# Attention in a fused block: scores as two 128 by 128 blocks and a 64 by 64 corner, two transposes, three ScalarE copies

**Profile.** One profiled execution on the slowest core, in us unless ns is written; L12 is line 12 of the kernel. 1 busy time (PEld: TensorE's weight loads), 2 busy tenths in 40 slices (PEclk: granted clock), 3 DMA queues, 4 the chain that ended last, 5 costly groups with the idle time before them and its releaser, 6 DMA issues.

```text
span 1369.5 us, 26474 instructions
## 1 busy us (share of the span) xinstructions
PE 1316.1 (96%) x8206; PEld 1166.5 (85%) x8207; DVE 983.6 (72%) x3030; ACT 996.5 (73%) x2697; POOL 887.3 (65%) x743
## 2 busy tenths in 40 slices
PE   3889999999999999999999999999999999999997
PEld 2468899878989898989898989898989898989996
DVE  7788677566677677767776777677767776777676
ACT  4655788787777777777777777777777777777775
POOL 1468766367766766676667666766686668667763
PEclk9899999999999999999999999999999999999999
DMA  9633777821002000100010001000100010001000
GB/s 328 230 102 107 220 220 215 175 97 46 16 1 62 21 12 1 63 20 13 1 62 24 9 1 62 24 9 1 62 24 9 1 63 28 5 5 55 20 1 32
DMA packets 54574, 83.87 MB, mean 61 GB/s; under 512 B 5552, under 2 KB 40496, under 8 KB 54448
## 3 DMA queue, kind: packets, MB, share of 16 engines
q1 hardware_dynamic: 44080, 57.10, 12.9%
q0 software_dynamic: 6912, 18.88, 5.6%
q10 hardware_dynamic: 3456, 6.29, 1.4%
HBM read 55.00 MB, written 27.26 MB: 60 GB/s over the span
## 4 chain that ended last, share of the span: by engine, by line
PE 82%; DVE 8%; DMA 3%; issue 3%; POOL 2%; ACT 2%; POOLq 0%; ACTq 0%; SPq 0%; DVEq 0%
PE bank L1110 54%; PE bank L1369 6%; PE bank L1348 6%; PE bank L1295 6%; PE bank L1370 4%; PE bank L1294 4%; DMA xs<-xn_rows,slot_cur 3%; POOL xs L472 2%; DVE oht L924 1%; DVE ohp L923 1%; DVE stats L778 1%; DVE xT L840 1%; PE bank L1247 0%; DMA xg<-in_x 0%; ACT xn L579 0%
## 5 line engine op out<-in xcount | busy, mean ns | idle before, releaser
L497 POOL TENSOR_TENSOR rot<-rot,keep 128x512 f32<-128x512 f32 x256 | 332.6, 1299 | 317.5 <-ACT rot L709 317.1
L502 POOL TENSOR_TENSOR qk<-qcos,rot 128x512 f32<-128x512 f32 x256 | 328.4, 1283 | 41.1 <-DVE qcos L1008 4.7
L1110 PE MATMUL bank<-xb,wqkv_hi 128*128 128x512 f32 x1024 | 342.9, 416 | 0.0
L1025 DVE TENSOR_SCALAR p<-p,rsum 128x128 f32<-128x128 f32 (+1 forms) x512 | 276.9, 580 | 9.0
L1016 DVE CUSTOM_DVE_ANT_0 p<-bank,keep 128x128 f32<-128x128 f32 (+1 forms) x512 | 146.0, 322 | 161.5 <-PE bank L1295 161.2
L1110 PE MATMUL bank<-wo_hi,ao 128*128 128x256 f32 x1024 | 244.9, 302 | 0.9 <-DVE ao L1066 0.9
L708 ACT COPY rot<-bank 64x512 f32<-64x512 f32 x256 | 149.1, 582 | 97.6 <-PE bank L1110 96.8
L718 ACT ACTIVATE p<-p,nmax 128x128 f32<-128x128 f32 (+1 forms) x512 | 216.2, 427 | 0.7 <-DVE nmax L1016 0.4
L1110 PE MATMUL bank<-xb,wqkv_lo 128*128 128x512 f32 x512 | 201.2, 393 | 0.0
L749 ACT CAST ao<-bank 128x256 fp32r<-128x256 f32 x256 | 95.2, 372 | 126.8 <-PE bank L1370 122.3
L1008 DVE TENSOR_TENSOR qcos<-bank,keep 128x512 f32<-128x512 f32 x256 | 175.7, 686 | 4.6 <-ACT rot L709 4.2
(11 more groups left out here) (168 smaller groups left out, 2784.2 us busy)
## 6 DMA issues: line engine op xcount, KB each, us to landing
slot_rows<-yc SPq DMA_DIRECT2D x80, 128.0 KB
ffn_stage<-in_we ACTq DMA_DIRECT2D x24, 256.0 KB, 3.5
qkv_stage<-in_wqkv SPq DMA_DIRECT2D x18, 256.0 KB
xg<-in_x SPq DMA_DIRECT2D x8, 512.0 KB, 8.4
xn_rows<-xn SPq DMA_DIRECT2D x8, 512.0 KB, 5.4
xT_groups<-xT_raw SPq DMA_DIRECT2D x8, 512.0 KB, 4.1
shared_rows<-ysh SPq DMA_DIRECT2D x8, 512.0 KB, 4.2
xb_raw<-xT_groups SPq DMA_DIRECT2D x8, 512.0 KB, 5.8
```

The source lines that it names most:

```text
L497: nc.gpsimd.tensor_tensor(rot, rot, sin, ALU.mult).then_inc(s["d_sin"], 1)
L502: nc.gpsimd.tensor_tensor(m["qk"][head_par][par][:, :], m["qcos"][par][:, :], m["rot"][par][:, :], ALU.add).then_inc(s["d_rope"], 1)
L1025: last = ts(m["p"][par][:, cols], m["p"][par][:, cols], m["rsum"][par][:, k:k + 1], None, ALU.mult)
L1110: last = mm(dst, w[a], v[b], start=start and i == 0, stop=stop and i == 2, skip_group_check=shared_bank)
```

**Starting point.**

| what | value |
| --- | --- |
| median of 3 runs | 1369.36 us (1366.87 to 1370.74) |
| profiled execution, its own time | 1371.45 us |
| its span, first to last instruction | 1369.5 us |
| PE busy | 1316.1 us (96%), 8206 matmuls |
| ACT busy | 996.5 us (73%) |
| DVE busy | 983.6 us (72%) |
| POOL busy | 887.3 us (65%) |
| chain that ended last, by engine | PE 82%, DVE 8%, DMA 3%, issue 3%, POOL 2%, ACT 2% |
| mean granted TensorE clock | 0.993 |

**Task.**

```python
xn = layernorm(x)                                   # x: 16 sequences x 256 tokens x 256
q, k, v = split(xn @ w_qkv.T)                       # 16 heads of 128
q, k = rope(q), rope(k)
scores = q @ k.T / sqrt(128)                        # per sequence and head, 256 x 256
valid = (j > i - 64) & (j <= i)                     # causal window of 64 keys
att = softmax(where(valid, scores, -inf))
s = (att @ v) @ w_o.T
g = silu(moe_ffn(xn))                               # 16 experts, top 2, and a shared one
x = x + s * g
```

**Modification.** The second block of scores shrinks from 192 to 128 keys, and the 64 by 64 corner that falls away (queries 128 to 191, keys 64 to 127) is computed by a third matmul into the rows 0 to 63, columns 192 to 255, of the bank: the place where the first block is masked anyway for the second. The probabilities fill 256 columns, which two transposes turn. Three ScalarE copies part the turned blocks into a `pT` of 320 columns, of which two 64 by 64 blocks are zeroed once. The values' copy of an odd unit moves to the following even unit, behind the exponentials; only that of the units 7, 15, 23 and 31 stays. Two splits of the next group's input and the second weights' copy move one unit later. TensorE's product with the values has 192 and 128 columns, as before.

```diff
@@ -65,8 +65,9 @@
 V_OUT = [("wv", 0), ("wo", 0), ("wo", 1), ("wv", 1), ("wv", 2), ("wo", 2), ("wo", 3)]
 V_OUT_STAGE = [0, 1, 2, 3, 2, 3, 2]
 V_OUT_FIRST = 2
-V_OUT_UNIT = [0, 1, 3, 4, 6]
-SPLIT_UNITS = (9, 11)
+V_OUT_UNIT = [0, 2, 3, 4, 6]
+SPLIT_UNITS = (10, 12)
+QB = 64
 W_ALL = QKV_PIECES + len(V_OUT)
 QUARTER = 2 * NT // 4
 LAST = NG - 2
@@ -82,7 +83,7 @@
 
 KEEP = {}
 at = 0
-for _n, _w in (("ident", P), ("cos", SEQ), ("sin", SEQ), ("mask", 320)):
+for _n, _w in (("ident", P), ("cos", SEQ), ("sin", SEQ), ("mask", 2 * P)):
     KEEP[_n] = (at, at + _w)
     at += _w
 KEEP_W = at
@@ -240,8 +241,8 @@
             m["rot"] = [sb(d, f"rot{i}", [P, GT]) for i in range(2)]
             m["qcos"] = [sb(d, f"qcos{i}", [P, GT]) for i in range(2)]
             m["qk"] = [[sb(d, f"qk{i}{k}", [P, GT]) for k in range(2)] for i in range(2)]
-            m["p"] = [sb(d, f"p{i}", [P, 384]) for i in range(2)]
-            m["pT"] = [sb(d, f"pT{i}", [P, 384]) for i in range(2)]
+            m["p"] = [sb(d, f"p{i}", [P, 2 * P]) for i in range(2)]
+            m["pT"] = [sb(d, f"pT{i}", [P, 5 * QB]) for i in range(2)]
             m["ao"] = [sb(d, f"ao{i}", [P, 2, SEQ], F32R) for i in range(2)]
             m["nmax"] = [sb(d, f"nmax{i}", [P, 2]) for i in range(2)]
             m["psum_"] = [sb(d, f"psum_{i}", [P, 2]) for i in range(2)]
@@ -714,7 +715,7 @@
 
             def exps(g, par):
                 act.wait_ge(s["d_max"], g + 1)
-                for k, cols in enumerate((slice(0, 128), slice(192, 384))):
+                for k, cols in enumerate((slice(0, P), slice(P, 2 * P))):
                     last = nc.scalar.activation(m["p"][par][:, cols], m["p"][par][:, cols], ACT.Exp, bias=m["nmax"][par][:, k:k + 1],
                                                 scale=-1.0, accum_out=m["psum_"][par][:, k:k + 1])
                 last.then_inc(s["d_exp"], 1)
@@ -742,14 +743,20 @@
                 for u in range(U):
                     g, h = it * U + u, u // 2
                     act.wait_ge(s["d_t"], g + 1)
-                    nc.scalar.copy(m["pT"][u % 2][:, :], bank[3][:, 0:384]).then_inc(s["d_te"], 1)
+                    pT = m["pT"][u % 2]
+                    nc.scalar.copy(pT[:, 0:2 * QB], bank[3][:, 0:2 * QB])
+                    nc.scalar.copy(pT[0:QB, 3 * QB:5 * QB], bank[3][0:QB, 2 * QB:4 * QB])
+                    nc.scalar.copy(pT[QB:P, :].rearrange("p (b n) -> p b n", n=QB)[:, 2:5:2, :],
+                                   bank[3][QB:P, 2 * QB:4 * QB].rearrange("p (b n) -> p b n", n=QB)).then_inc(s["d_te"], 1)
                     if more or u + 1 < U:
                         exps(g + 1, (u + 1) % 2)
+                    if u % 8 in (2, 4, 6) and (more or h - 1 + GJ < H):
+                        v_out(it * H + GJ + h - 1, ((u - 1) // 8 + 1) % 2, (h - 1) % 4)
                     act.wait_ge(s["d_pv"], g + 1)
                     nc.scalar.copy(m["ao"][u % 2][:, 0, :], bank[4][:, 0:SEQ]).then_inc(s["d_ahi"], 1)
                     if more or u + 4 < U:
                         swap_halves(g + 4, u % 2)
-                    if u % 2 and (more or h + GJ < H):
+                    if u % 8 == 7 and (more or h + GJ < H):
                         v_out(it * H + GJ + h, (u // 8 + 1) % 2, h % 4)
                     if more and u in SPLIT_UNITS:
                         act.wait_ge(s["xx_in"], 16 * it + 32)
@@ -1010,10 +1017,9 @@
 
             def masked_max(g, par):
 
-                dve.wait_ge(s["d_init"], 1)
                 wait_apart(dve, s["d_s"], g + 1, s["dve_carrier"])
-                for k, (cols, to) in enumerate(((slice(0, 128), slice(0, 128)), (slice(128, 320), slice(192, 384)))):
-                    last = nc.vector.tensor_tensor_reduce(out=m["p"][par][:, to], in0=bank[2][:, cols], in1=mask[:, cols], scale=-SCALE,
+                for k, cols in enumerate((slice(0, P), slice(P, 2 * P))):
+                    last = nc.vector.tensor_tensor_reduce(out=m["p"][par][:, cols], in0=bank[2][:, cols], in1=mask[:, cols], scale=-SCALE,
                                                           scalar=3e38, op0=ALU.add, op1=ALU.min, accum_out=m["nmax"][par][:, k:k + 1])
                 last.then_inc(s["d_max"], 1)
 
@@ -1032,7 +1038,8 @@
             times_cos(2, 0)
             weights_lo(0)
             for par in range(2):
-                last = nc.vector.memset(m["p"][par][:, 128:192], 0.0)
+                nc.vector.memset(m["pT"][par][QB:P, 3 * QB:4 * QB], 0.0)
+                last = nc.vector.memset(m["pT"][par][0:QB, 2 * QB:3 * QB], 0.0)
             last.then_inc(s["d_init"], 1)
             masked_max(0, 0)
             normalise(0, 0)
@@ -1291,8 +1298,9 @@
                 wait(pe, s["d_max"], g)
                 q, k = m["qk"][par]
                 at = b * SEQ
-                mm(bank[2][:, 0:128], q[:, at:at + 128], k[:, at:at + 128], start=True, stop=True)
-                mm(bank[2][:, 128:320], q[:, at + 128:at + 256], k[:, at + 64:at + 256], start=True, stop=True).then_inc(s["d_s"], 1)
+                mm(bank[2][:, 0:P], q[:, at:at + P], k[:, at:at + P], start=True, stop=True)
+                mm(bank[2][:, P:2 * P], q[:, at + P:at + 2 * P], k[:, at + P:at + 2 * P], start=True, stop=True)
+                mm(bank[2][0:QB, 3 * QB:4 * QB], q[:, at + P:at + P + QB], k[:, at + QB:at + P], start=True, stop=True).then_inc(s["d_s"], 1)
 
             def project_out(it, u):
 
@@ -1336,6 +1344,7 @@
             for n in ("c_hlo", "c_yev"):
                 pe.wait_ge(s[n], ST)
             pe.wait_ge(s["w_lo"], QKV_PIECES + 1)
+            pe.wait_ge(s["d_init"], 1)
 
             def units(it, first, end, more):
                 for u in range(first, end):
@@ -1344,7 +1353,7 @@
                         scores(g + 1, ((u + 1) // 2) % 2, (u + 1) % 2)
 
                     pe.wait_ge(s["d_pn"], g + 1)
-                    for k in range(3):
+                    for k in range(2):
                         last = nc.tensor.transpose(bank[3][:, k * P:(k + 1) * P], m["p"][u % 2][:, k * P:(k + 1) * P], m["ident"])
                     last.then_inc(s["d_t"], 1)
                     if it == 0 and u == 1:
@@ -1366,8 +1375,9 @@
                     pe.wait_ge(s["d_ve"], it * H + GJ * (u // 8 + 1))
                     pe.wait_ge(s["d_te"], g + 1)
                     v, col = m["v"][(u // 8) % 2], (h % 4) * HD
-                    mm(bank[4][:, 0:192], v[:, 2 * b, col:col + HD], m["pT"][u % 2][:, 0:192], start=True, stop=False, skip_group_check=True)
-                    mm(bank[4][:, 128:256], v[:, 2 * b + 1, col:col + HD], m["pT"][u % 2][:, 256:384], start=False, stop=True,
+                    pT = m["pT"][u % 2]
+                    mm(bank[4][:, 0:3 * QB], v[:, 2 * b, col:col + HD], pT[:, 0:3 * QB], start=True, stop=False, skip_group_check=True)
+                    mm(bank[4][:, 2 * QB:4 * QB], v[:, 2 * b + 1, col:col + HD], pT[:, 3 * QB:5 * QB], start=False, stop=True,
                        skip_group_check=True).then_inc(s["d_pv"], 1)
                     if ahead:
                         project(xs, (h + 2) % H, b, 1, False, True).then_inc(s["d_proj"], 1)
@@ -1396,8 +1406,9 @@
     ang = (inv[:, None] * np.arange(SEQ, dtype=f)[None, :]).astype(f)
     keep[:, slice(*KEEP["cos"])] = np.concatenate([np.cos(ang), np.cos(ang)])
     keep[:, slice(*KEEP["sin"])] = np.concatenate([-np.sin(ang), np.sin(ang)])
-    q = np.concatenate([np.repeat(i[:, None], 128, 1), np.repeat(128 + i[:, None], 192, 1)], 1)
-    k = np.concatenate([np.arange(128), 64 + np.arange(192)])[None, :]
+    q = np.concatenate([np.repeat(i[:, None], P, 1), np.repeat(P + i[:, None], P, 1)], 1)
+    k = np.tile(np.arange(2 * P)[None, :], (P, 1))
+    k[0:QB, 3 * QB:4 * QB] = np.arange(QB, 2 * QB)
     keep[:, slice(*KEEP["mask"])] = np.where((k <= q) & (k > q - WINDOW), 0.0, MASKED)
     route = np.zeros((P, ROUTE_W), f)
     route[:, slice(*ROUTE["tri"])] = i[:, None] < i[None, :]
```

**Effect.** Change in run time: +3.3%.

The changed kernel takes 1414.88 us (median of 4 runs, 1412.16 to 1418.37) against 1370.05 us before in the same session: ratio 1.0328, 95% interval 1.0298 to 1.0357. It is 45 us slower, 0.175 us for each of the 256 units.

The account below looks back on a forecast made before the run. TensorE was taken to bound attention. From 1369.4 us, 23 us were subtracted for 0.09 us saved a unit and 4 us added for waits, giving about 1350 us, likely between 1341 and 1364.

Parts of the forecast that it names:

- TensorE sets the pace of attention: Attention, 250 to 1360 us: TensorE busy 1101.85 of 1110 us, in order, at full clock; about 4.2 us a unit.
- a dropped transpose saves about 0.11 us a unit: TensorE, each of 256 units: one 128-column transpose removed, at 0.86 ns a column about 0.11 us.
- the corner costs 0.11 us by its columns: TensorE's added fp32 matmul, two passes of 64 columns: 0.11 us, which the narrower second block saves; at most 0.14 us.
- the price of a small instruction: TensorE: router transposes of 16 columns, four in 0.42 us and one in 0.21, gave at least about 0.07 us each.
- three ScalarE copies still end in time: ScalarE's pT copies: 0.82 us instead of 0.48, leaving 0.17 us slack in plain units; TensorE waits estimated at 4 us in all.
- The strongest way to the other side: TensorE's corner at 0.105 us a small pass eats the transpose's saving; copies add 0.03 us a unit: near 1377 us; slower 0.10.
- price per pass: TensorE's small passes in the unfavourable case: 0.105 us each, a quarter of the 0.42 us of four 16-column router transposes.

**Why the prediction was wrong.**

Forecast were 1350 us and a saving of 20 us; measured was a loss of 45 us. The main cause of the measured time: the new corner matmul has weights of 128 by 64 between matmuls of 128 by 128 weights, and at both changes of width the weight load no longer runs ahead of its matmul. With the corner's weights made 128 wide, its 64 streamed columns kept and its output in free columns, the kernel took 1360.12 us instead of 1414.88; with the narrow weights and the output in those same free columns it took 1416.64. So the narrow shape alone costs 55 us, 0.21 us in each of 256 units.

- That TensorE sets the pace of attention, so that its instructions are to be counted: right. It was busy 1144 of 1150 us after, and the list of waits between 600 and 1200 us held none of it.
- That a dropped transpose saves about 0.11 us a unit: right where no narrow weights stand ahead. From the first transpose to the output projection it was 0.24 us with three; with two it was 0.13 us in the kernel without a corner and 0.15 us with the full-width corner. In the changed kernel itself it was 0.19 us, so there most of that saving went back to the change of width.
- That the corner costs 0.11 us by its columns, 0.14 us at most by the price of a small instruction: this is the step that failed. It had no term for the change of width, and it used a floor, the least that a small instruction costs, as the most that the corner could cost. The corner with all that hangs on it cost 0.35 us a unit, measured by leaving it out (1324.99 us). Of that, 0.21 us is the change of width and the rest its passes: a second corner directly behind the first cost only 0.14 us (1450.13 us). From the first score pass to the output projection a unit took 0.79 us before, 0.58 us without a corner and 0.98 us with it: the saving of 0.21 us came as forecast, and the corner took back 0.40.
- That three ScalarE copies still end in time, at a cost of 4 us: they did end in time, but partly by luck, and the 4 us did not show. TensorE's loads for the product with the values waited 4.6 us in all, less than the 12.1 us of before, and the slower unit, 4.41 us, left the copies more room than the forecast gave them. Without the corner, at some 4.0 us a unit, these loads waited 22.3 us. The profile names nothing that they waited for; in the unit that was read the third copy ended at 805.83 and the load began at 805.94, so the copies are likely the next limit, which no run tested.
- The strongest way to the other side was named as small passes of 0.105 us each, ending near 1377 us. It had the right place, the corner, but a price per pass; the runs show a price per change of shape, on top of some 0.08 us a pass (0.17 us for the two passes of the full-width corner). It was too small by 38 us, and it would have been the same for full-width weights, with which the kernel took 1360.12 us.

The price per pass was read off four router transposes of 16 columns. These stand behind matmuls with weights of another shape, and the price was taken between the four, which are alike, so it held the cost within one shape and not the cost of arriving at it. The trace of before had a possible sign of that cost. In its timelines of PE and PEld the router's matmuls with 16-column weights begin their load and their matmul at the same moment, where loads in attention begin ahead:

```profile
48.34 1.89 PE L1128 MATMUL bank<-xT_raw,small_raw 128*16 128x512 f32 x4
```

```profile
48.34 0.11 PEld L1128 LDWEIGHTS bank<-xT_raw,small_raw 128*16 128x16 f32 x2
```

The load starts with the matmul as the corner's does, behind transposes with other weights, and nothing that it waited for is named. But the program has a wait of TensorE for ScalarE in front of this matmul, so the row hints at the cost and does not give it.

The Trainium skill, "TensorEngine Tiling (Array Packing)", Key Properties, says that a change of the tiling mode, and not of the tile alone, drains TensorE, and that page of the Trainium skill counts 128×64 among the modes. If 128 by 64 weights put TensorE into that mode, the corner is two such changes a unit, and the traces agree: the corner starts 0.32 us behind the block before it instead of 0.22 with full-width weights, and the transposes start 0.26 us behind the corner instead of 0.17. That these gaps are the array running empty is the Trainium skill's word; the runs show that they come with the change of width, go with it, and are not paid again by a second matmul of the same width.

**What to carry to other kernels.**

A matmul with fewer weight columns than its neighbours is not priced by its streamed columns alone: each change of weight width, there and back, cost about 0.1 us here, as much as a whole transpose. Before splitting off a corner on TensorE, look in the trace for a matmul whose weight load starts together with it though no wait is named, and try to keep the weights at full width or to put like shapes side by side. Leaving the small matmul out, and widening it without using the extra rows, are two cheap edits that tell its price apart from the rest of a change.

**What the runs showed of the hardware that was not expected.**

Within one width no load was late: the second of two 64-column corners had 0.0 us idle before its loads, while the first had 15.9 us in 264 loads. Even at full width 64 streamed columns cost more than half of 128: the corner took 0.17 us where a block of 128 columns takes 0.22. Why was not tested.

VectorE's normalising of the probabilities grew cheaper though nothing of it was changed: the first operation of each pair, 128 by 128 in both kernels, took 852 ns on average before and 511 ns after. The traces show what this goes with. The first operation begins while GpSimd is at work, nearly always on its addition into `qk`, in 252 of 256 units before and in 249 after, and in all but one of these it ends 0.07 to 0.10 us after GpSimd's operation does; those that began outside took 0.29 us at most. In the unit of before that was read, the pair lasted 1.21 us from 808.80, while GpSimd added from 808.41 to 809.69; after, the pair at 808.00 began late in GpSimd's operation from 807.12 and lasted 0.69 us. Edits to TensorE's corner alone, which shift the two engines against each other, changed the average of this VectorE operation: 821 ns without the corner, 397 ns with the corner twice. TensorE's loads waited for this operation 2.3 us in all before and 1.1 us after, so VectorE's 110 us less of busy time brought nothing.
